# Cross attention with routed experts on one core: order of SyncE's loads within a step

## The diff under test

In a step, SyncE now issues the gathers of slots first. Behind them comes the load of x_T, with its wait for the query products, and only then input rows, context and residual, each for a group one later than before: rows of group j+1, context of group j and residual of group j-2 in step j. The waits that keep a buffer from being overwritten are shifted by the same one group. What is loaded, and by which queue, stays as it was.

```diff
-                if load and group_no(load) >= 2:
-                    sp.wait_ge(s_st1, n(load, 4, -4))
-                    load_rows(load)
-                if norm and group_no(norm) >= AHEAD:
-                    sp.wait_ge(s_v, n(norm, 2, -2))
-                    load_context(norm)
-                if attend:
-                    if group_no(attend) >= 2:
-                        added = held(sp, n(attend, 2, -2))
-                        sp.wait_ge(s_const, POOL_MADE)
-                        sp.wait_ge(s_x1, added)
-                    sp.dma_start(x_res[:, slot(attend), :, :], of_x(attend)).then_inc(s_xr[slot(attend)], 16)
                 for quad in (extra_slots_of(j), slots_of(j)):
                     load_slots(quad)
                 if load and group_no(load) >= 1:
                     sp.wait_ge(s_q, n(load, 2))
                     sp.dma_start(x_T[:, :, :], of_xT(load)).then_inc(s_xT, 16)
+                if load and 1 <= group_no(load) < NG - 1:
+                    upcoming = ((j + 1) // 2, (j + 1) % 2)
+                    sp.wait_ge(s_st1, n(upcoming, 4, -4))
+                    load_rows(upcoming)
+                if load and group_no(load) >= AHEAD:
+                    sp.wait_ge(s_v, n(load, 2, -2))
+                    load_context(load)
+                if project:
+                    if group_no(project) >= 2:
+                        added = held(sp, n(project, 2, -2))
+                        sp.wait_ge(s_const, POOL_MADE)
+                        sp.wait_ge(s_x1, added)
+                    sp.dma_start(x_res[:, slot(project), :, :], of_x(project)).then_inc(s_xr[slot(project)], 16)
```

## The computation

```python
def step(sums, inp):                       # scan over the positions of a sequence
    q_t, k_t, v_t = inp
    sums = sums + jnp.einsum('bhd,bhk->bhdk', k_t, v_t)
    return (sums, jnp.einsum('bhdk,bhd->bhk', sums, q_t))
...
out = (res / jnp.cumsum(qp, axis=1)).reshape(N, L, -1) @ Wo + bo   # qp = elu(q) + 1, kp = elu(k) + 1
...
h = relu(hidden @ W1 + b1); sel = argmax(softmax(h @ W2 + b2))
for e in range(E):
    mask = (sel == e)[..., None]
    out = out + ((hidden * mask) @ expert_W[e] + expert_b[e]) * mask
...
x = x + xattn(layernorm(x), ctx, ctx)
x = x + ffn(layernorm(x))
```

## Where the time went without the edit

| what | value |
|---|---|
| time, median of 3 (lowest, highest) | 1095.95 us (1091.53, 1099.08) |
| profiled execution: its own time, span of the trace | 1094.84 us, 1093.1 us |
| TensorE busy | 1010.3 us, 92% |
| VectorE, GpSimd, ScalarE busy | 81%, 61%, 34% |
| TensorE in the chain that ended last | 78% |
| SyncE's and others' queue q1 | 107.03 MB in 35.0% of the 16 engines' span |
| x_T load, issue to landing | 3.9 us (median), 512 KB |
| scales store, issue to landing | 1.6 us (median), 2 KB |

### Profiler output for the unedited kernel

How to read it: one execution, slowest core, us unless ns; L and a number is a source line. 1 busy time by engine, 2 the same in 40 slices (tenths; PEclk the granted TensorE clock), 3 DMA queues, 4 the chain that set the end, 5 groups by cost and what they waited for, 6 DMA issues and landing times.

```text
span 1093.1 us, 37612 instructions
## 1 busy us (share of the span) xinstructions
PE 1010.3 (92%) x15724; PEld 722.2 (66%) x15724; DVE 882.7 (81%) x1910; ACT 374.9 (34%) x581; POOL 668.5 (61%) x576
## 2 busy tenths in 40 slices
PE   5579999999999999999999999999999999998583
PEld 2356666667667777777667777677677776776472
DVE  5478888898888988888888888888898888895552
ACT  2223333334333333334333333334333333331220
POOL 4323555555766666666766666667766665665755
PEclk9889999999999999999999999999999999998887
DMA  5646343443545554454555544455545544351551
GB/s 168 165 107 207 103 135 109 120 130 125 166 137 157 163 154 129 124 154 151 163 138 157 161 139 122 143 155 153 163 131 166 156 119 126 106 151 40 161 177 52
DMA packets 90920, 152.52 MB, mean 140 GB/s; under 512 B 19325, under 2 KB 57856, under 8 KB 90624
## 3 DMA queue, kind: packets, MB, share of 16 engines
q1 hardware_dynamic: 67184, 107.03, 35.0%
q0 software_dynamic: 12672, 33.84, 8.5%
q10 hardware_dynamic: 10896, 9.25, 3.6%
HBM read 98.20 MB, written 36.13 MB: 123 GB/s over the span
## 4 chain that ended last, share of the span: by engine, by line
PE 78%; DVE 10%; DMA 4%; issue 4%; POOL 1%; ACT 1%; SPq 1%; DVEq 0%; POOLq 0%
PE b_a L981 24%; PE b_b L986 17%; PE b_s L1084 9%; PE b_b L1031 6%; PE b_s L1008 5%; PE b_b L1041 5%; DVE stage L688 3%; PE b_s L1021 3%; PE b_s L1049 2%; PE b_a L976 2%; PE b_s L1069 2%; DVE kp L697 2%; DMA scales<-rstd 1%; DVE st L846 1%; DMA scale<-scales 1%
## 5 line engine op out<-in xcount | busy, mean ns | idle before, releaser
L688 DVE TENSOR_TENSOR stage<-b_s,causal 128x1024 f32<-128x1024 f32 x192 | 225.4, 1214 | 19.8 <-PE b_s L1008 16.0
L485 POOL DMA_INDIRECT out<-rows x136 | 160.3, 1178 | 44.9 <-issue 34.3
L477 POOL DMA_INDIRECT buckets<-row,place x128 | 141.3, 1104 | 34.5 <-issue 33.6
L981 PE MATMUL b_a<-x_T,wq_sb 128*128 128x512 f32 x256 | 127.8, 623 | 18.1 <-POOL x_T L502 12.6
L981 PE MATMUL b_a<-ctxT,wk_sb 128*128 128x512 f32 x256 | 120.9, 616 | 11.0 <-DMA bias_k<-in_L_xattn_bk 9.6
L494 POOL TENSOR_TENSOR onehots<-onehots,onehot 128x32 bf16<-128x32 bf16 x32 | 7.8, 244 | 193.5 <-DVE place L831 186.8
L986 PE MATMUL b_b<-wo_sb,attT 128*128 128x256 f32 x512 | 120.6, 389 | 3.8 <-DVE attT L903 3.8
L986 PE MATMUL b_b<-wv_sb,ctxT 128*128 128x256 f32 x512 | 118.9, 385 | 0.0
L518 POOL TENSOR_TENSOR x_res<-x_res,bias_o 128x1024 f32<-128x1024 f32 x32 | 105.4, 3294 | 14.1 <-DMA x_res<-in_x 13.7
L1084 PE MATMUL b_s<-we_sb,x3T 128*128 x464 | 113.1, 388 | 0.8 <-issue 0.7
L564 ACT ACTIVATE ex<-b_a,bias_k 128x512 f32<-128x512 f32 x64 | 44.0, 687 | 195.5 <-PE b_a L981 188.4
(11 more groups left out here) (126 smaller groups left out, 1778.6 us busy)
## 6 DMA issues: line engine op xcount, KB each, us to landing
rows<-buckets SPq DMA_DIRECT2D x136, 130.0 KB
x_in<-in_x SPq DMA_DIRECT2D x32, 512.0 KB, 3.9
ctxT<-in_ctx SPq DMA_DIRECT2D x32, 512.0 KB
x_T<-in_xT SPq DMA_DIRECT2D x32, 512.0 KB, 3.9
qsel<-qp SPq DMA_DIRECT2D x256, 64.0 KB, 2.4
x_res<-in_x SPq DMA_DIRECT2D x32, 512.0 KB
scale<-scales ACTq DMA_DIRECT2D x32, 256.0 KB, 3.8
out<-rows POOLq DMA_INDIRECT x136, 3.5
```

What stands on the lines that cost most here:

```text
L477: pool.indirect_dma_start(buckets, bass.IndirectOffsetOnAxis(place[:, slot(route), t:t + 1], 0), row[:, slot(route), t, :], None).then_inc ...
L485: pool.indirect_dma_start(out.rearrange("t p n -> (t p) n"), bass.IndirectOffsetOnAxis(rows2[:, r, TOKEN:TOKEN + 1].bitcast(U32), 0), rows ...
L688: dve.tensor_tensor(dst.rearrange("p g h s q -> p g (h s) q"), b_s[:, :, 256 * t:256 * t + 256].rearrange("p g (a q) -> p g a q", q=C), ca ...
L981: last = pe.matmul(dst, w[:, k, P * h:P * h + P], rows[:, k, :], start=(k == 0), stop=(k == KC - 1))
```

## A guess before measuring

The prediction took TensorE to set the pace in the steady steps, with the delay there fitting into free time. It summed 1095.95 us, less 2, plus 3, to 1097 us, no change, range 1084 to 1123.

## On the chip

Change in run time: +4.7%.

The kernel after takes 1146.31 us (median of 10 runs, 1141.5 to 1150.66) against 1095.18 us before. The ratio is 1.047, with a 95% interval of 1.0445 to 1.0495. It is clearly slower. The profiled execution has a span of 1148.5 us, 55.4 us more than the 1093.1 us of before.

A forecast was written before the change was run, and what follows sets the result against it.

The forecast's parts named there:

- nothing to win: Steady steps: TensorE busy 98.88 of 100 us, so earlier loads win at most about one us in a hundred.
- 2 us won against 3 us lost: First three or four steps: gain of 0 to 4 us from earlier loads, against 1 to 4 us from a delayed broadcast.
- the place of the collision: Steady steps: store of scales and its broadcast meet the end of four loads, 2 MB; x_T's product starts 1 to 3 us later.
- 2.8 us of room: Steady step: GpSimd idle 1.35 us after x_T's product, x2n ready another 1.5 us before use; the delay should fit.
- The way to the other side: Strongest slower case: scale lands 4 us later, x2n about 1 us late in each of 28 steps, about 1125 us.

## Review

### Why the prediction was wrong

**The main cause.** The change puts three loads of 512 KB right behind the load of x_T, a few us before ScalarE stores 2 KB of scales and reads them back broadcast, and in the same moment in which GpSimd scatters routed rows. From the issue of that store to the issue of the read-back it took 1.44 us before and 5.11 us after in steps 12 to 30, and 2.27 and 6.80 us in steps 4 to 9, which have no routed slots yet. GpSimd waits for the read-back in its program order, ahead of the second norm, so it was held in all 32 steps (144.4 us, before 54.9 us). Runs with the moved loads left in place show what this costs. With the second norm moved ahead of that wait and with a third buffer of row, so that late scattered rows hold nothing up, the kernel took 1097.58 us (ratio 1.0014), although the store was still late by 2.8 us. With the third buffer alone it took 1149.34 us (1.0479), with the second norm first alone 1136.65 us (1.037). So the late read-back and the late scattered rows together account for the loss in steps 4 to 31, which took 809.1 us with both edits, 818.4 us before and 868.7 us after. How much the two edits would have gained without the moved loads is not known in full: the second norm first gave 8 us there (1087.55 us), and both edits were not run.

**Right: nothing to win.** The prediction said that TensorE, busy for 98.88 of 100 us, left about 1% to win, and that no moved load ended a wait of TensorE. No gain appeared. For the first steps it put 2 us won against 3 us lost; up to step 4 the kernel lost 4.7 us net, and no gain is to be seen there.

**Right: the place of the collision.** It named the store of scales and its broadcast as what the four loads would meet, and GpSimd's product of x_T with scale as what would come late. That is what the trace shows. In steps 12 to 30 its size was right too, at the top of the range given: it expected the product 1 to 3 us later, and it came about 3 us later (14 us behind x_T's load, before 11).

**Wrong: that the delay would fit into 2.8 us of room, which was the step that failed.** The prediction read the room, and the delay, from one step at 572 to 592 us, and took both for those of all steps. In steps 4 to 9 there was next to none: before the change GpSimd already waited 2.5 to 3.7 us for scale there, and x2n, the input of the second norm's transposes, was done only 0.5 to 1.2 us before TensorE took it up. The product came 4 us later, and TensorE waited 2.9 to 4.1 us for x2n in each. These six steps cost 25.2 us. TensorE's clock came with it: the granted clock from 100 to 300 us was 0.93, between the 2.4 GHz level, at which it stood before (1.00), and the 1.2 GHz level, and in the trace the eight transposes behind such a wait took 1.97 us, not 1.09. With the second norm first the waits and the low clock both went, and the six steps took 168.6 us (before 169.0).

**Wrong: the room looked at one consumer only.** In the later steps x2n was in time but for two of them, and still each step lost 1.2 us, 25.1 us in all. The late product of GpSimd there runs beside kp, a product on VectorE, which takes 0.66 us alone and ends about 0.55 us after GpSimd's when the two overlap; the two kp of a step went from 2.6 to about 3.9 us. TensorE then waited for VectorE's vsel and stage, 36.2 us in 42 waits over the whole kernel, where it had waited 8.0 us before. The Trainium skill says in "SBUF — State Buffer", section "SBUF: two separate sides", that a VectorE operation with two inputs from SBUF and a GpSimd operation that reads SBUF exclude each other, the later one blocked until the other is done; the trace agrees (662.56 to 663.57 us for a kp beside a product that ended at 663.03 us).

**Missed: the scattered rows.** The prediction did not ask what else was in flight. VectorE's sum into row waits for the rows scattered two groups before. This wait, 0.5 us in all before, was 11.6 us in 17 steps after. With the second norm first, it was 43.6 us beside the loads of after and 0.4 us beside those of before, with the scatters issued at the same point of the step, 4.6 us behind x_T's load. The third buffer of row ended it.

**The way to the other side.** The prediction's alternative was x2n 1 us late in each of 28 steps and 1125 us, which lay above the end of its own range at 1123. Its delay of about 4 us was right, but not its path or its size: 51 us were lost, half in six steps at 4.2 us each through x2n, half in 21 steps at 1.2 us each, mostly through VectorE. Slower by over 1% got too small a chance, 0.30, since the only store of scales that the prediction read from the loaded start of the kernel (7.90 us, against a median of 1.6 us) already spoke for a delay of 4 us or more.

**What the parts did.** The gathers of routed slots put first, alone, cost 1.3% (1108.75 us), with steps 4 to 9 nearly unchanged (170.4 us, before 169.0); there the residual landed behind the gathers, which it doesn't after the change. The load of the context alone behind x_T left the time as it was (1095.11 us): store to read-back rose to 2.16 us, and that did fit. The input rows or the residual alone were not tried. What lengthened the steps of the gathers-first kernel beside the wait for the residual stays open.

### What to carry to other kernels

Before moving bulk loads to an earlier point, list the small transfers in flight at that point and who waits for each, in program order behind it too: a 2 KB store whose reader followed 1.4 us behind it held up an engine by 3 to 4 us more behind 2 MB of loads. Read the room for a delay in each kind of step, since a room of 2.8 us in a later step was one of 0.5 to 1.2 us in the early ones. When one wait is removed and the time hardly moves, look at what the waiting engine now does later; here two waits had to go together: 1137 us with the first gone, 1149 us with the second gone, 1098 us without both.

### What the runs showed of the hardware

- A store of 2 KB issued by ScalarE is not kept clear of loads issued by SyncE. With 2 MB of loads issued from 5.3 us before it on, it held its reader back for 5.11 us (6.80 us where the first load went out 3.3 us before it); with 1 MB from 5.5 us before it on for 2.16 us, with 0.5 MB at the same distance for 1.44 us. In both kinds of steps the reader was issued 10.1 to 10.4 us behind the first load, about when the last one landed. The Trainium skill says in "DMA: Bandwidth & Descriptors", section "Queues, rings and completion order", that a DMA engine takes turns between the queues by packets, but also that the write that signals a DMA's end lands only after every earlier write of that engine, across its queues. By the first alone one would expect a small store to lose little; the times here agree with the second. No run here tells the store's own data from its signal.
- The read-back itself was not slower. It took 3.6 us from issue to landing after the change and 3.8 us before (medians); what came late was its start.
- Of the loads of one burst the first lands nearly as ever and the last pays. The page of the kernel after has these medians from issue to landing (the last column, us); before, x_T and x_in took 3.9 us each.

```profile
x_in<-in_x SPq DMA_DIRECT2D x32, 512.0 KB, 5.9
ctxT<-in_ctx SPq DMA_DIRECT2D x32, 512.0 KB, 7.5
x_T<-in_xT SPq DMA_DIRECT2D x32, 512.0 KB, 4.2
...
x_res<-in_x SPq DMA_DIRECT2D x32, 512.0 KB, 8.7
```

- Putting the second norm ahead of the product of x_T, in the kernel before, made it faster by 0.76% (1087.55 us, ratio 0.9897 to 0.9951), which had not been looked for.
